# Second layer of a two-layer transformer kernel: ten units of first-batch maxima in place of sixteen, unread matmuls around the norm transpose, and stacked parts in 16-row blocks

**Profiler page.** The page is one execution under the profiler, slowest core; times in us unless marked ns, Lnnn a source line. Parts: engine busy times, 40 slices in busy tenths (PEclk is TensorE's granted clock), DMA queues, the critical chain, the costliest instruction groups (busy, mean ns, idle before and its releaser), DMA issues.

```text
span 455.2 us, 9181 instructions
## 1 busy us (share of the span) xinstructions
PE 344.5 (76%) x3265; PEld 215.6 (47%) x3265; DVE 319.5 (70%) x599; ACT 257.2 (57%) x571; POOL 137.6 (30%) x187
## 2 busy tenths in 40 slices
PE   3687777778867861546679777989989997789686
PEld 1244445545544550334536543445545554556564
DVE  4698998899999968989555637787760306756440
ACT  2386886697858822566643330015558783777542
POOL 4056666578765752323400530000000000000000
PEclk9798998798988865755799978999999999999999
DMA  7418431000000000000000377720000000000001
GB/s 200 127 51 273 139 96 24 0 2 1 2 0 1 2 1 0 0 1 1 0 2 1 88 181 177 134 40 0 1 2 10 1 2 0 1 1 1 1 1 46
DMA packets 16506, 18.41 MB, mean 40 GB/s; under 512 B 1404, under 2 KB 15918, under 8 KB 16174
## 3 DMA queue, kind: packets, MB, share of 16 engines
q1 hardware_dynamic: 16452, 17.89, 15.2%
q10 hardware_dynamic: 16, 0.00, 0.0%
HBM read 9.43 MB, written 3.77 MB: 29 GB/s over the span
## 4 chain that ended last, share of the span: by engine, by line
PE 42%; DVE 30%; issue 12%; ACT 9%; POOL 5%; DVEq 1%; ACTq 0%; POOLq 0%
DVE nmax L1479 7%; PE ps L1208 4%; PE ps L1193 4%; PE ps L1101 3%; ACT arena L592 3%; DVE nm L1650 3%; PE ps L849 3%; DVE share L1492 3%; DVE xmax L1570 3%; PE ps L1172 2%; PE ps L1148 2%; DVE xhat L1402 2%; PE ps L942 2%; PE ps L1288 2%; PE ps L1346 2%
## 5 line engine op out<-in xcount | busy, mean ns | idle before, releaser
L432 POOL TENSOR_SCALAR share<-arena,prec 128x512 f16<-128x512 f32 x128 | 90.5, 707 | 59.8 <-ACT prec L584 53.6
L592 ACT ACTIVATE arena<-ps,nmax 128x512 f32<-128x512 f32 x128 | 86.9, 684 | 34.0 <-DVE nmax L1479 33.6
L1479 DVE TENSOR_REDUCE nmax<-ps 128x2 f32<-128x1024 f32 x64 | 77.8, 1215 | 7.2 <-PE ps L942 6.8
L419 POOL TENSOR_TENSOR rstd<-vareps,neghalf 128x4 f32<-128x4 f32 x12 | 12.1, 1012 | 197.9 <-DVE vareps L1395 197.8
L942 PE MATMUL ps<-k_st,q_st 128*128 128x512 bf16 x128 | 50.6, 423 | 11.0 <-ACT arena L592 9.1
L955 PE MATMUL ps<-ident,share 128*128 128x128 f16 x512 | 44.3, 237 | 5.9 <-POOL share L432 4.9
L1492 DVE TENSOR_SCALAR share<-ps 128x1024 bf16<-128x1024 f16 x64 | 43.4, 678 | 2.6 <-PE ps L955 2.4
L955 PEld LDWEIGHTS ps<-ident,share 128*128 128x128 f16 x512 | 37.1, 107 | 16.8 <-issue 7.6
L967 PE MATMUL ps<-vi,share 128*128 128x8 bf16 x512 | 23.2, 169 | 17.5 <-DVE share L1492 16.5
L1692 DVE TENSOR_REDUCE nm<-ps 128x128 f32 (+1 forms) x64 | 28.4, 487 | 9.8 <-PE ps L1174 9.6
L736 ACT ACTIVATE arena<-ps 128x512 f32<-128x512 f32 x32 | 19.2, 600 | 24.6 <-PE ps L1195 24.3
(11 more groups left out here) (205 smaller groups left out, 701.2 us busy)
## 6 DMA issues: line engine op xcount, KB each, us to landing
q_st<-scr_q SPq DMA_DIRECT2D x6, 384.0 KB
k_st<-scr_k SPq DMA_DIRECT2D x6, 384.0 KB
k_st<-zeros SPq DMA_DIRECT2D x1, 2048.0 KB, 10.6
k_st<-zeros SPq DMA_DIRECT2D x1, 1536.0 KB, 8.0
scr_i<-q_st SPq DMA_DIRECT2D x2, 384.0 KB, 2.6
scr_k<-share SPq DMA_DIRECT2D x5, 128.0 KB, 2.4
scr_k<-arena SPq DMA_DIRECT2D x5, 128.0 KB, 7.0
x<-in_x SPq DMA_DIRECT2D x2, 256.0 KB, 2.9
```

What stands on the lines that cost most here:

```text
L432: w = pool.tensor_scalar(p16[:, r, j, q, :], pexp[:, r, j, q, :], prec[:, j, q:q + 1], H16, ALU.mult, ALU.add)
L592: nc.scalar.activation(pexp[:, r, j, q, :], ps[:, 2 * j + q, :], ACT.Exp, bias=nmax[:, j, q:q + 1], accum_out=psums[:, j, q:q + 1]).then_i ...
L1479: nc.vector.tensor_reduce(nmax[:, j, :], ps[:, 2 * j:2 * j + 2, :], AX.X, ALU.max, negate=True)\
```

**Starting point.**

| what | value |
|---|---|
| time, median of 3 runs | 458.72 us (456.45 to 459.36) |
| profiled execution, its own time | 456.91 us |
| span of the profiled execution | 455.2 us |
| TensorE matmuls busy | 344.5 us (76%) |
| VectorE busy | 319.5 us (70%) |
| ScalarE busy | 257.2 us (57%) |
| DMA: moved in all | 18.41 MB, mean 40 GB/s |

**Reference program.**

```python
def _attend(q, k, v, mask):
    scale = jax.lax.rsqrt(jnp.asarray(D_K, q.dtype))
    logits = jnp.einsum('bhqd,bhkd->bhqk', q, k) * scale
    if mask is not None:
        logits = jnp.where(mask, logits, jnp.asarray(NEG_INF, logits.dtype))
    w = jax.nn.softmax(logits.astype(jnp.float32), axis=-1).astype(q.dtype)
    return jnp.einsum('bhqk,bhkd->bhqd', w, v)
...
nx = _ln(x, ln1_scale, ln1_bias)
qkv = nx @ W_qkv
q, k, v = (_heads(qkv[..., i * D_MODEL:(i + 1) * D_MODEL], B, L) for i in range(3))
causal = jnp.tril(jnp.ones((L, L), jnp.bool_))[None, None]
ctx = _attend(q, k, v, causal)
attn = jnp.transpose(ctx, (0, 2, 1, 3)).reshape(B, L, D_MODEL) @ W_self_out
```

**Patch.** There are three parts. The sixteen units become ten: six hold two blocks side by side in the same four banks (128 and 384 keys of one head group, or 256 and 256 of two), four hold a 512-key block alone; from unit 2 on they alternate between the two sets of four banks, and each has one or three unread matmuls ahead of it. Unit 0 alone now stands ahead of the second batch's projections, with six unread matmuls behind it and three more between the norm's transpose and the projections. The stacks are copied in blocks of 16 rows (and one of 8), five for the queries and five for the keys of a batch in place of three of 24 rows each; the order of part products over the rows changes, those of high and middle parts are issued first, and the row of ones is stored at the start.

```diff
@@ -54,10 +55,12 @@
 HW = 5 * N // 2
 KOFF = [0, N, 2 * N, N + 384]
 AHEAD = 4
-FILL_FIRST = {0: 6, 1: 3}
-ORDER = (0, 2, 1, 3)
+MAX_UNITS = (((0, 0, 0), (0, 2, P)), ((0, 3, 0),), ((1, 0, 0), (1, 2, P)), ((1, 3, 0),), ((0, 1, 0), (1, 1, 2 * P)),
+             ((2, 0, 0), (2, 2, P)), ((2, 3, 0),), ((3, 0, 0), (3, 2, P)), ((3, 3, 0),), ((2, 1, 0), (3, 1, 2 * P)))
+UNIT_ENDS = (2, 3, 5, 6, 8, 10, 11, 13, 14, 16)
 UNITS0 = 16
-SINGLE = 5
+FILL_NORM = 6
+FILL_PROJ = 3
 FILL = 3
 FILL_WAIT = 10
 FILL_UNIT = 0
@@ -189,8 +192,8 @@
         ps = ctx.enter_context(nc.psum_tensor("ps", [P, 8, N], F32))
 
         scr_i = nc.dram_tensor("scr_i", [B, 1 + PARTS, P, N], BF16, kind="Internal").ap()
-        scr_q = nc.dram_tensor("scr_q", [B, PARTS, P, N], BF16, kind="Internal").ap()
-        scr_k = nc.dram_tensor("scr_k", [B, 2 * PARTS - 1, P, N], BF16, kind="Internal").ap()
+        scr_q = nc.dram_tensor("scr_q", [B, PARTS + 1, P, N], BF16, kind="Internal").ap()
+        scr_k = nc.dram_tensor("scr_k", [B, PARTS + 1, P, N], BF16, kind="Internal").ap()
         scr_m = nc.dram_tensor("scr_m", [B, PARTS * H, N], BF16, kind="Internal").ap()
 
 
...
@@ -269,7 +273,7 @@
             return [1, 2, 4, 5][g // B]
 
         def unit_bank(u):
-            return 4 if u >= SINGLE and u % 2 else 0
+            return 4 if u >= 2 and u % 2 == 0 else 0
 
         def bank16(k):
             return ps[:, k, :].bitcast(FP16)
@@ -342,33 +346,48 @@
             fill(1)
             place(1)
 
+            sp.wait_ge(k_ones, 1)
+            sp.wait_ge(a_pv, 2 * B * H)
+            sp.dma_start(k_st[DATA:ROWS, :].rearrange("t (h n) -> t h n", n=N),
+                         ones_k[:].unsqueeze(1).to_broadcast([PARTS, B * H, N])).then_inc(s_ones, 16)
+
             def by_head(t):
                 return t.rearrange("(d h) n -> h d n", d=DH)
 
+            def stack(dst, b, row, src):
+                sem_ = s_stk[("q" if dst is q_st else "k") + str(b)]
+                sp.dma_start(dst[row:row + src.shape[0] * DH, b * H * N:(b + 1) * H * N],
+                             src.rearrange("t (d h) n -> (t d) (h n)", d=DH)).then_inc(sem_, 16)
+
             for b in range(B):
-                for p, made in enumerate((s_hi, s_mid, s_lo)):
-                    sp.wait_ge(made, 2 * b + 1)
-                    sp.dma_start(by_head(scr_q[b, p]), qp[b][:, p, :]).then_inc(s_scr[b], 16)
-                    sp.wait_ge(made, 2 * b + 2)
-                    sp.dma_start(by_head(scr_k[b, p]), kp[b][:, p, :]).then_inc(k_scr[b], 16)
-                    if p + PARTS < 2 * PARTS - 1:
-                        sp.dma_start(by_head(scr_k[b, p + PARTS]), kp[b][:, p, :]).then_inc(k_scr[b], 16)
-                sp.wait_ge(s_scr[b], 16 * PARTS)
-                for u in range(PARTS):
-                    at = PARTS * u * DH
-                    sp.dma_start(q_st[at:at + PARTS * DH, b * H * N:(b + 1) * H * N],
-                                 scr_q[b].rearrange("t (d h) n -> (t d) (h n)", d=DH)).then_inc(s_stk["q%d" % b], 16)
-                sp.wait_ge(k_scr[b], 16 * (2 * PARTS - 1))
+                sp.wait_ge(s_hi, 2 * b + 1)
+                sp.dma_start(by_head(scr_q[b, 0]), qp[b][:, 0, :]).then_inc(q_early[b], 16)
+                sp.wait_ge(s_hi, 2 * b + 2)
+                sp.dma_start(by_head(scr_k[b, 0]), kp[b][:, 0, :]).then_inc(k_early[b], 16)
+                sp.wait_ge(s_mid, 2 * b + 1)
+                sp.dma_start(by_head(scr_q[b, 1]), qp[b][:, 1, :]).then_inc(q_early[b], 16)
+                sp.wait_ge(s_mid, 2 * b + 2)
+                sp.dma_start(by_head(scr_k[b, 1]), kp[b][:, 1, :]).then_inc(k_early[b], 16)
+                sp.dma_start(by_head(scr_q[b, 3]), qp[b][:, 0, :]).then_inc(q_late[b], 16)
+                sp.wait_ge(s_lo, 2 * b + 1)
+                sp.dma_start(by_head(scr_q[b, 2]), qp[b][:, 2, :]).then_inc(q_late[b], 16)
+                sp.wait_ge(s_lo, 2 * b + 2)
+                for at in (2, 3):
+                    sp.dma_start(by_head(scr_k[b, at]), kp[b][:, 2, :]).then_inc(k_late[b], 16)
+                sp.wait_ge(q_early[b], 32)
+                stack(q_st, b, 0, scr_q[b, 0:2])
+                stack(q_st, b, 48, scr_q[b, 0:2])
+                sp.wait_ge(k_early[b], 32)
                 sp.wait_ge(a_pv, 2 * B * H)
-                for u in range(PARTS):
-                    at = PARTS * u * DH
-                    sp.dma_start(k_st[at:at + PARTS * DH, b * H * N:(b + 1) * H * N],
-                                 scr_k[b, u:u + PARTS].rearrange("t (d h) n -> (t d) (h n)", d=DH))\
-                        .then_inc(s_stk["k%d" % b], 16)
-
-            sp.wait_ge(k_ones, 1)
-            sp.dma_start(k_st[DATA:ROWS, :].rearrange("t (h n) -> t h n", n=N),
-                         ones_k[:].unsqueeze(1).to_broadcast([PARTS, B * H, N])).then_inc(s_ones, 16)
+                for row in (0, 16, 32):
+                    stack(k_st, b, row, scr_k[b, 0:2])
+                sp.wait_ge(q_late[b], 32)
+                stack(q_st, b, 16, scr_q[b, 1:3])
+                stack(q_st, b, 32, scr_q[b, 2:4])
+                stack(q_st, b, 64, scr_q[b, 2:3])
+                sp.wait_ge(k_late[b], 32)
+                stack(k_st, b, 48, scr_k[b, 2:4])
+                stack(k_st, b, 64, scr_k[b, 2:3])
 
             for b in range(B):
                 sp.wait_ge(m_Ts, b + 1)
@@ -1124,39 +1143,43 @@
             pe.wait_ge(f_mul, 2 * NC)
             second_product(1, ffw2).then_inc(f_out, 1)
 
+            def unread(n, bank):
+                for _ in range(n):
+                    mm(ps[:, bank, :], vi[:, 0:P], vi[:, feat(0)], start=True, stop=True)
+
             def max_unit(u):
 
-                g, q = u // NB, ORDER[u % NB]
-                n = (q + 1) * P
-                if u % NB == 0:
-                    pe.wait_ge(s_k1, g + 1)
                 if u == 0:
                     pe.wait_ge(s_raw, 2)
                     pe.wait_ge(s_v, 1)
-                elif u <= SINGLE - 1:
-                    pe.wait_ge(m_max, u)
-                elif u == SINGLE:
+                elif u == 1:
+                    pe.wait_ge(m_max, UNIT_ENDS[0])
+                elif u == 2:
                     pe.wait_ge(s_raw, 4)
                     pe.wait_ge(s_v, 2)
                 else:
-                    pe.wait_ge(m_max, u - 1)
+                    pe.wait_ge(m_max, UNIT_ENDS[u - 2])
                 bank = unit_bank(u)
-                for _ in range(FILL_FIRST.get(q, 0) if u >= SINGLE else 0):
-                    mm(ps[:, bank, :], vi[:, 0:P], vi[:, feat(0)], start=True, stop=True)
-                for k in range(4):
-                    rows = slice(32 * k, 32 * k + 32)
-                    mm(ps[:, bank + k, 0:n], qraw[0][rows, q * P:(q + 1) * P], k1m[rows, g, 0:n],
-                       start=True, stop=False)
-                for k in range(4):
-                    t = mm(ps[:, bank + k, q * P:n], identb[:], mask_qk[:], start=False, stop=True)
-                t.then_inc(m_scores, 1)
+                if u > 2:
+                    unread(3 if len(MAX_UNITS[u]) == 1 else 1, bank)
+                for g, q, at in MAX_UNITS[u]:
+                    n = (q + 1) * P
+                    pe.wait_ge(s_k1, g + 1)
+                    for k in range(4):
+                        rows = slice(32 * k, 32 * k + 32)
+                        mm(ps[:, bank + k, at:at + n], qraw[0][rows, q * P:(q + 1) * P], k1m[rows, g, 0:n],
+                           start=True, stop=False)
+                    for k in range(4):
+                        t = mm(ps[:, bank + k, at + q * P:at + n], identb[:], mask_qk[:], start=False, stop=True)
+                    t.then_inc(m_scores, 1)
 
             pe.wait_ge(k_rest, 6)
             max_unit(0)
-            max_unit(1)
+            unread(FILL_NORM, 6)
             norm_T(7)
+            unread(FILL_PROJ, 6)
             project_qkv(1)
-            for u in range(2, UNITS0):
+            for u in range(1, len(MAX_UNITS)):
                 max_unit(u)
 
 
@@ -1166,7 +1189,7 @@
 
                     bank, ring = (q, NB) if i < H + AHEAD else (q % 2, 2)
                     if i == H:
-                        pe.wait_ge(m_max, UNITS0 - 1)
+                        pe.wait_ge(m_max, UNITS0)
                     else:
                         pe.wait_ge(m_max, UNITS0 + NB * (i - H) + q + 1 - ring)
                     mm(ps[:, bank, 0:n], q_st[0:DATA, i * N + q * P:i * N + n], k_st[0:DATA, i * N:i * N + n],
@@ -1224,18 +1247,17 @@
                 for _ in range(n):
                     mm(ps[:, 4, :], vi[:, 0:P], qi[:, feat(0)], start=True, stop=True)
 
-            pe.wait_ge(m_max, UNITS0 - 1)
-            for _ in range(FILL_WAIT):
-                mm(ps[:, 0, :], vi[:, 0:P], vi[:, feat(0)], start=True, stop=True)
+            pe.wait_ge(m_max, UNIT_ENDS[-2])
+            unread(FILL_WAIT, 4)
             shift_T(0)
-            pe.wait_ge(s_stk["q1"], 16 * PARTS)
-            pe.wait_ge(s_stk["k1"], 16 * PARTS)
```

(30 more changed lines are left out.)

**Effect.** Run time went up by 2.2%.

| what | before | after |
|---|---|---|
| time, median | 458.18 us (456.45 to 459.36) | 468.26 us (466.72 to 469.38) |
| ratio to before | | 1.0221, 95% interval 1.0174 to 1.0267 |
| span of the profiled execution | 455.2 us | 465.0 us |

What follows compares the result with a forecast made beforehand. The prediction took the later of the last first-batch maximum (about 7.5 us earlier) and the last stack (some 5 us earlier) as the bound, expecting the stacks to bind: 5 to 6 us gained from 458.18, giving 453.0 us (450.0 to 456.5).

Steps and rivals of the forecast that it cites:

- five turns in place of six: Stack copies: five 16-row blocks need five queue turns, three 24-row copies six; some 5 us earlier over both batches, starts included.
- counter-case: Stack copies: a 16-row block costs as much as a 24-row copy (3 us), ending 24 us later, about 480 us; slower 0.09.
- first chain: Projections through the last first-batch maximum: full clock saves 2.6 us, ten even units 5 us; ends about 7.5 us earlier.
- the stacks bind: Before the second batch's maxima: the last stack, ending near 298 us with hardly any slack, limits the gain to 5 to 6 us.
- two chains: The second batch's maxima start when the later is through: the last first-batch maximum with its shift parts, or the last stack.

**Why the prediction was wrong.**

**The main cause.** The prediction was 453.0 us (450.0 to 456.5), and the time was 468.26. What made the kernel slower are the 16-row copies onto adjacent partitions. Put alone into the kernel before, they gave 468.90 us; with the 24-row copies put back into the changed kernel it took 457.96 us; and with the same 16-row copies landing on every fourth partition it took 452.41 us. A 16 KB row took 2.14 us with 16 adjacent partitions, 1.22 us (first batch) and 1.49 us (second) in the 24-row copies, and 1.25 us spread out.

**The step that failed: five turns in place of six.** The prediction priced the copies by turns of the DMA engines: a 24-row copy takes two turns and three of them six, five blocks of 16 or 8 rows take five, so the new stacks would land some 5 us earlier. The count was right; the length of a turn, which the prediction took to be the same for both without a reason, was not. In the old copies 12 packets were in flight, in the new ones 16, but 16 packets at 2.14 us move 122 GB/s, fewer than 12 at 1.22 us, which move 164 (first batch). By those medians, six turns take 7.3 us in the first batch and 8.9 us in the second; four of 2.14 and one of 2.0 take 10.6 us. That is 6.6 and 3.4 us more for the queries and keys of a batch, where the prediction had some 5 us less over both batches.

The runs show this at both places. Before, the stretch from the first batch's to the second batch's stacks was 18.3 us long (261.83 to 280.11), after it 24.0 us (259.79 to 283.82): the second batch's stacks are issued only when its split parts have landed in the scratch memory, and the wait for that grew and shrank with the time of the first batch's copies: 5.7 us before, 12.3 us after and 4.6 us with the copies spread. From the issue of the second batch's stacks to the first matmul that reads them 19.9 us became 23.3. These 5.7 and 3.4 us, less the 2.0 us by which the first batch's stacks were issued earlier, moved the start of the second batch's scores from 300.0 to 307.1. Where a turn of 16 rows is as short as the old ones, with the copies spread, the time was 452.41 us, inside the range that was forecast.

In these runs the rate followed the span of partitions written: in the changed kernel 8 adjacent rows with 8 packets in flight take 2.0 us each, so about 64 GB/s; 16 adjacent rows move 122 to 123; 16 rows spread over partitions 0 to 63 move 211 to 214 GB/s in the steady part. Number of copies, engines, sources and bytes are the same in the last two. Why the 24-row copies moved 164 GB/s in the first batch and 131 in the second is not shown.

The Trainium skill, "SBUF — State Buffer", section "Door 1: The DMA port swizzle (why `[64,N]` ≈ `[32,N]`)", says that four adjacent partitions share one port on the DMA side, that partitions 0 to 15 reach four ports (about 109 GB/s at most) and 0 to 63 reach eight (about 218). The traces agree in kind, with 122 to 123 and 211 to 214 GB/s; for four ports the measurement is the higher one, and it decides. The Trainium skill, "DMA: Bandwidth & Descriptors", section "Why a DMA increments its semaphore by 16 and not by 1", says that a copy runs on the largest number of engines up to 16 that divides its row count: 12 for 24 rows, 16 for 16. The trace agrees, with 12.0 and 16.0 packets in flight.

That groups of just four partitions share a limit was not measured by itself; only that 16 rows spread out are fast and 16 adjacent ones slow.

**The counter-case had the right direction and a wrong size.** The prediction named the copies' cost as the way to end slower, at 480 us, if a 16-row block cost as much as a 24-row copy (3 us). By the medians above a block of 16 rows costs 2.1 us and a 24-row copy 2.4 to 3.0 us; it is the larger number of copies, ten in place of six for a batch, that makes the sum longer.

**The first chain was right in kind, somewhat larger than forecast, and hidden.** The prediction held that the projections would lose the low clock and save 2.6 us, and that ten even units would save 5 us. The four projection rows took 1.96 us in place of 3.75, at a granted clock of 1.00 in place of 0.50, and VectorE's waits ahead of the maxima fell from 12.3 to 1.3 us. The last maximum ended 10.6 us earlier in the span, about 9.2 us when counted from the residual sum that precedes it (257.31 before, 255.90 after). Counted in the same way, the end of the projections came 2.8 us earlier, and the stretch from there to the last maximum was 6.4 us shorter. None of that reached the end: with the 24-row copies put back, TensorE waited 10.3 us for the stacks, and the time was 457.96 us where before it was 458.31.

**The statement that the stacks bind was right.** The prediction said that they had hardly any slack and ended near 298; the DMA records put their end at 298.9, and TensorE waited 0.4 us for them even before the change. Faster stacks and sixteen units gave 458.15 us, ten units and the old stacks 457.96 us, both together 452.41 us, where before it was 458.31: two chains ended at nearly the same time, and a gain needed both to be shorter.

**A second price of the wait, which the prediction left out.** After standing idle for 18 us TensorE ran at a granted clock of 0.50 (1.2 GHz) until about 311 us, and from the start of the second batch's scores the rest of the program took 157.9 us in place of 155.2. This is 2.7 of the 9.8 us of span lost. The other runs bear out that the clock goes with it: where TensorE waited for the stacks at a granted clock of 0.50, the rest took 157.3 us (ten units, 24-row copies), 158.6 us (sixteen units, 16 adjacent rows) and 159.3 us (ten units, copies spread); where the clock was 1.00 there (sixteen units, copies spread), 156.2 us. Each is one execution, and no run changed the clock alone.

**What to carry to other kernels.**

Where two chains meet at nearly the same moment, price both before forecasting a gain from either. Price a copy by what it moves in GB/s at the span of partitions that it writes, not by the number of engines or turns: 16 rows on adjacent partitions at 122 GB/s were slower than 24 rows on fewer engines at 131 to 164. If the order of rows is free, as in a contraction, a step of four partitions in the destination needs no further instruction; here it brought 16 us against the same copies on adjacent partitions (468.26 to 452.41 us) and 5.5 us against the 24-row copies (457.96 us).

**What was not expected of the hardware.**

A packet's time followed how close together the rows written at one time lay, and hardly how many they were: 2.14 us with 16 in 16 adjacent rows, 2.0 us with 8 in 8 adjacent rows, 1.25 us with 16 spread over 64. A DMA share above 1 (1.09) stood beside 131 GB/s: the share of busy engines does not tell the rate. With the spread copies a wait of 2.8 us for the stacks was followed by about 6 us at a granted clock of 0.50.
